# The last batch of a style stage: x kept in a buffer of its own, its sums moved, pairs in two PSUM buffers

## The diff under test

From pair (8, 1) of the last batch on, every second pair is rescored into the first half of `ps_a` and not into `ps_s`, and PE waits for the exponentials of the pair before the last one, not of the last one. After the step, PE does the two blocks of sums first and then the two blocks of values. The last batch's x goes into a part of `xc` (the projections' input buffer, unused by then), and is loaded near the begin of the last step. ACT takes two of the four sums over x ahead of the copy of the exponentials' sums, and two after the rough reciprocals; `recip_count` on DVE goes ahead of the reciprocals' refinement. All later uses of the last batch's x read the new buffer.

```diff
+    FIRST_TURN = (8, 1)
+    LAST_FILL = (6, "max")
+    def in_turns(s, i, last, any_i=0):
+        return last and (s, i) >= FIRST_TURN and (any_i or i == 1)
     def has_scores(s, kind):
...
         xf = sb("xf", [P, CT, T])
+        x_last = xc[:, 0, :, :]
         work = sb("work", [P, CT, T])
...
                         move_moments(b - 1, 3)
+                    if tail == 2:
+                        sp.wait_ge(xc_lo_made, 2 * (B - 1))
+                        sp.wait_ge(keep_b_made, B - 1)
+                        load_final(b, x_last)
                     if tail < 2:
...
                         store(b - 1)
+                    if late and tail < 2:
                         sp.wait_ge(stored, DMA * b)
...
                 step(B - 1, 1, tail=2)
-                keep_x(B - 1)
+                keep_x(B - 1, x=x_last)
                 instance_stats(B - 1)
...
-                def exp_pair(b, s, i, first=False):
+                def exp_pair(b, s, i, first=False, last=False):
                     hg, m = s // 2, s % 2
...
                         act.wait_ge(weighed, HG * b + hg - 1)
-                    nc.scalar.activation(probs[:, hg % 2, 2 * m:2 * m + 2, i, :], ps_s[:, :, :], ACT.Exp,
+                    nc.scalar.activation(probs[:, hg % 2, 2 * m:2 * m + 2, i, :],
+                                         ps_a[:, 0, :, :] if in_turns(s, i, last) else ps_s[:, :, :], ACT.Exp,
                                          scale=SCALE).then_inc(exped, 1)
...
                 step(B - 1, 1, "last")
-                copy_raw(B - 1, GROUPS - 1)
+                for n in range(2):
+                    sums(B - 1, n, x=x_last)
                 copy_den(B - 1)
...
                 rough_recip(B - 1)
+                copy_raw(B - 1, GROUPS - 1)
+                for n in range(2, 4):
+                    sums(B - 1, n, x=x_last)
                 write_recips(B - 1)
                 place_recips(B - 1)
-                for n in range(4):
-                    sums(B - 1, n)
                 for t in range(CT):
...
                 step(B - 1, 1, "last", tail=2)
+                recip_count(B - 1)
                 newton_in(B - 1)
...
                 keep_recips(B - 1)
-                recip_count(B - 1)
-                normalise(B - 1)
+                normalise(B - 1, x_last)
                 for t in range(CT):
...
-                def rescore_pair(b, par, s, i, first=False):
+                def rescore_pair(b, par, s, i, first=False, last=False):
                     hg, m = s // 2, s % 2
...
                     if not (first and s == 0 and i == 0):
-                        pe.wait_ge(exped, PAIRS * b + 2 * s + i)
+                        pe.wait_ge(exped, PAIRS * b + 2 * s + i - in_turns(s, i, last, 1))
+                    if last and (s, i) == FIRST_TURN:
+                        pe.wait_ge(turn_read, turn(b, LAST_FILL) + 1)
                     for e in range(2):
-                        ins = nc.tensor.matmul(ps_s[:, e, :],
+                        ins = nc.tensor.matmul(ps_a[:, 0, e, :] if in_turns(s, i, last) else ps_s[:, e, :],
                                                k_stack[64 * e:64 * e + K_MAX, par, j, col:col + P],
...
-                def weigh(b, hg, i, is_sum, par, first=False):
+                def weigh(b, hg, i, is_sum, par, first=False, waits=False):
                     g, half = hg // 2, hg % 2
-                    if not is_sum:
+                    if not is_sum or waits:
                         pe.wait_ge(exped, PAIRS * b + 4 * hg + 3 + i)
...
                 step(B - 1, 1, "last")
-                for i in range(2):
-                    for is_sum in range(2):
-                        weigh(B - 1, HG - 1, i, is_sum, 1)
+                for is_sum in (1, 0):
+                    for i in range(2):
+                        weigh(B - 1, HG - 1, i, is_sum, 1, waits=True)
```

More of the change, by code:

```diff
@@ L1803, in move_moments, with load_final @@
                                      ).then_inc(moments_moved[g % 2], DMA)
-                def load_final(b):
-                    sp.dma_start(xf[:, :, :], x_v[b]).then_inc(xf_loaded, DMA)
+                def load_final(b, dst=xf):
+                    sp.dma_start(dst[:, :, :], x_v[b]).then_inc(xf_loaded, DMA)
                     sp.dma_start(keep_b8[:, :], keep[b].broadcast_to([P, T])).then_inc(keep_b_loaded, DMA)
@@ L1868, in _ @@
                     sp.wait_ge(finished, B + t)
-                    sp.dma_start(out_v[B - 1][:, t, :], xf[:, t, :]).then_inc(stored, DMA)
+                    sp.dma_start(out_v[B - 1][:, t, :], x_last[:, t, :]).then_inc(stored, DMA)
                 sp.wait_ge(stored, DMA * (B + 1))
@@ L1903, in square_v, with keep_x @@
                                             v, v, ALU.mult).then_inc(vv_made, 1)
-                def keep_x(b, first=False):
+                def keep_x(b, first=False, x=xf):
                     n_keep_b_loaded = counted_to(pool, DMA * (b + 1))
@@ L1916, in keep_x @@
                     pool.wait_ge(xf_loaded, DMA * (b + 1))
-                    nc.gpsimd.tensor_tensor(xf[:, :, :], xf[:, :, :],
+                    nc.gpsimd.tensor_tensor(x[:, :, :], x[:, :, :],
                                             keep_b[:, :].unsqueeze(1).to_broadcast([P, CT, T]), ALU.mult
@@ L2036, in rough_recip, with sums @@
                     nc.scalar.activation(rough[:, :], rough[:, :], ACT.Exp, scale=-1.0).then_inc(rough_made, 1)
-                def sums(b, n, first=False):
+                def sums(b, n, first=False, x=xf):
                     t, is_square = n // 2, n % 2
@@ L2045, in sums @@
                         act.wait_ge(summed, 4 * b + n)
-                    nc.scalar.activation(junk[:, :], xf[:, t, :], (ACT.Copy, ACT.Square)[is_square],
+                    nc.scalar.activation(junk[:, :], x[:, t, :], (ACT.Copy, ACT.Square)[is_square],
                                          accum_out=(sum_x, sum_xx)[is_square][:, t:t + 1]).then_inc(summed, 1)
@@ L2078, in step @@
                         if kind != "pre":
-                            exp_pair(b, s, 0, first)
+                            exp_pair(b, s, 0, first, kind == "last")
                         if has_max(s, kind):
@@ L2086, in step @@
                         if kind != "pre":
-                            exp_pair(b, s, 1, first)
+                            exp_pair(b, s, 1, first, kind == "last")
                         for key in extras_of(s, kind):
@@ L2237, in recip_count, with normalise @@
                     nc.vector.reciprocal(small[:, RCNT, 0:1], count[:, :]).then_inc(counted, 1)
-                def normalise(b):
+                def normalise(b, x=xf):
                     dve.wait_ge(rstd_made, b + 1)
@@ L2242, in normalise @@
                     for t in range(CT):
-                        nc.vector.tensor_scalar(xf[:, t, :], xf[:, t, :], small[:, MEAN, t:t + 1],
+                        nc.vector.tensor_scalar(x[:, t, :], x[:, t, :], small[:, MEAN, t:t + 1],
                                                 small[:, RSTD, t:t + 1], ALU.subtract, ALU.mult
@@ L2279, in last_together @@
                     dve.wait_ge(rooted, B + t)
-                    nc.vector.tensor_tensor(xf[:, t, :], xf[:, t, :], work[:, t, :], ALU.mult
+                    nc.vector.tensor_tensor(x_last[:, t, :], x_last[:, t, :], work[:, t, :], ALU.mult
                                             ).then_inc(styled, 1)
                     dve.wait_ge(styled, B + t)
-                    nc.vector.tensor_tensor(xf[:, t, :], xf[:, t, :], mean[:, t, :], ALU.add
+                    nc.vector.tensor_tensor(x_last[:, t, :], x_last[:, t, :], mean[:, t, :], ALU.add
                                             ).then_inc(finished, 1)
@@ L2464, in step @@
                         if kind != "pre":
-                            rescore_pair(b, par, s, 0, first)
+                            rescore_pair(b, par, s, 0, first, kind == "last")
                         if has_scores(s, kind):
@@ L2471, in step @@
                         if kind != "pre":
-                            rescore_pair(b, par, s, 1, first)
+                            rescore_pair(b, par, s, 1, first, kind == "last")
                         if has_scores(s, kind):
```

## The program it belongs to

```python
q = einsum('oc,bct->bot', Wq, x) + bq          # k, v from kv in the same way
attn = softmax(einsum('bhqd,bhdk->bhqk', q * scale, k))    # masked by kv_mask
mean = einsum('bhqk,bhkd->bhqd', attn, v)
ex2 = einsum('bhqk,bhkd->bhqd', attn, v * v)
std = sqrt(relu(ex2 - mean * mean))
xm = x * m                                     # m: mask of positions
mu = sum(xm) / n_valid                         # per channel
var = sum(xm * xm) / n_valid - mu * mu
out = ((xm - mu) / sqrt(relu(var) + EPS) * m * std + mean) * m
```

## Where the time went without the edit

| what | us |
|---|---|
| median of 3 runs | 1819.24 (1817.93 to 1825.03) |
| profiled execution: time, span | 1819.37, 1817.6 |
| rescoring of the last batch's pair (8, 1) begins | 1761.11 |
| root of the batch before with its two table loads, ACT | 1772.61 to 1776.26 |
| last pair's exponentials end, ACT | 1789.88 |
| last four blocks of weighing begin, PE | 1789.63, 1790.49, 1791.35, 1792.21 |
| copy of the sums of exponentials begins, ACT | 1793.32 |
| sums over x, ACT | 1800.85 to 1803.84 |
| statistics of x, POOL | 1803.98 to 1806.04 |
| last DVE instruction ends | 1814.34 |

### Profiler output for the unedited kernel

How to read it: one execution, slowest core, us unless ns; L and a number is a source line. 1 busy time by engine, 2 the same in 40 slices (tenths; PEclk the granted TensorE clock), 3 DMA queues, 4 the chain that set the end, 5 groups by cost and what they waited for, 6 DMA issues and landing times. The chain is left out here.

```text
span 1817.6 us, 32721 instructions
## 1 busy us (share of the span) xinstructions
PE 1610.0 (89%) x11072; PEld 1111.4 (61%) x11072; DVE 1169.2 (64%) x2301; ACT 965.8 (53%) x2062; POOL 322.3 (18%) x336
## 2 busy tenths in 40 slices
PE   5889999989899999779999999948999899899993
PEld 5777777777777777668888888823333333323320
DVE  5777777798888888764222222347787777768762
ACT  3666666676666666552111111204576566666674
POOL 3011111121111111112222222210121302212112
PEclk9899999999999999979999999967999999999997
DMA  6344444465444444522111012263465466546511
GB/s 214 72 101 102 105 104 103 114 165 141 113 120 117 117 119 107 158 106 87 36 36 35 35 35 67 93 122 100 126 155 145 116 167 137 139 125 168 120 58 60
DMA packets 139761, 197.30 MB, mean 109 GB/s; under 512 B 20432, under 2 KB 72280, under 8 KB 139640
## 3 DMA queue, kind: packets, MB, share of 16 engines
q1 hardware_dynamic: 134280, 181.05, 38.4%
q0 software_dynamic: 3024, 10.23, 1.8%
q10 hardware_dynamic: 2336, 4.46, 0.7%
HBM read 93.75 MB, written 42.73 MB: 75 GB/s over the span
## 5 line engine op out<-in xcount | busy, mean ns | idle before, releaser
L2171 DVE TENSOR_REDUCE style_mx<-style_ps_a 128x2 f32<-128x1024 f32 x256 | 308.7, 1221 | 54.3 <-PE style_ps_a L2400 52.3
L2013 ACT ACTIVATE style_probs<-style_ps_s 128x1024 f32<-128x1024 f32 x256 | 261.4, 1021 | 137.8 <-PE style_ps_s L2424 120.8
L453 ACT ACTIVATE attn_sc<-attn_sc,attn_neg_max 128x256 f32<-128x256 f32 x512 | 254.3, 503 | 79.5 <-DVE attn_neg_max L614 78.3
L614 DVE CUSTOM_DVE_ANT_0 attn_sc<-attn_sc,attn_mask_add 128x256 f32<-128x256 f32 x512 | 210.8, 467 | 18.4 <-DVE attn_sc L603 0.2
L1183 DVE TENSOR_TENSOR mlp_g_lo<-mlp_g,mlp_g_hi 128x512 fp32r<-128x512 f32 x64 | 53.9, 842 | 261.3 <-POOL mlp_g_hi L1071 261.3
L1132 ACT ACTIVATE mlp_g<-mlp_ps_h,mlp_b_col 128x256 f32<-128x256 f32 x128 | 53.7, 471 | 289.0 <-PE mlp_ps_h L1249 289.0
L463 ACT ACTIVATE attn_probs_t<-attn_ps_t 128x1024 f32<-128x1024 f32 x128 | 130.8, 1022 | 138.8 <-PE attn_ps_t L829 138.6
L2424 PEld LDWEIGHTS style_ps_s<-style_q_stack,style_k_stack 51*128 51x128 f32 x512 | 48.7, 186 | 237.2 <-ACT style_probs L2013 204.6
L2424 PE MATMUL style_ps_s<-style_q_stack,style_k_stack 51*128 51x512 f32 x512 | 130.4, 506 | 37.2 <-ACT style_probs L2013 24.9
L829 PE MATMUL attn_ps_t<-attn_ident,attn_sc 128*128 128x128 f32 x1024 | 140.3, 282 | 23.8 <-ACT attn_probs_t L463 23.8
L603 DVE TENSOR_TENSOR attn_sc<-attn_ps_s,attn_mask_mul 128x1024 f32<-128x1024 f32 x128 | 155.6, 1216 | 0.1
(11 more groups left out here) (211 smaller groups left out, 3462.6 us busy)
## 6 DMA issues: line engine op xcount, KB each, us to landing
attn_q_stack<-attn_qk_hi SPq DMA_DIRECT2D x256, 64.0 KB, 2.0
attn_k_stack<-attn_qk_hi SPq DMA_DIRECT2D x240, 64.0 KB, 2.0
style_qk_rows<-style_qk_hi SPq DMA_DIRECT2D x28, 512.0 KB, 3.0
style_q_stack<-style_qk_rows SPq DMA_DIRECT2D x32, 384.0 KB, 6.7
style_k_stack<-style_qk_rows SPq DMA_DIRECT2D x32, 384.0 KB, 9.4
attn_q_stack<-attn_qk_lo SPq DMA_DIRECT2D x128, 64.0 KB, 2.0
x<-attn_x_res SPq DMA_DIRECT2D x16, 512.0 KB, 3.0
attn_k_stack<-attn_qk_lo SPq DMA_DIRECT2D x120, 64.0 KB, 2.0
```

Source lines behind the costliest of these rows:

```text
L453: nc.scalar.activation(sc[:, u % NS, h, t, :], sc[:, u % NS, h, t, :], ACT.Exp, bias=neg_max[:, u % NS, h, t:t + 1], scale=-1.0, accum_out ...
L614: nc.vector.tensor_tensor_reduce(out=sc[:, s, h, t, :], in0=sc[:, s, h, t, :], in1=mask_add[:, t, :], scale=-1.0, scalar=3e38, op0=ALU.add ...
L2013: nc.scalar.activation(probs[:, hg % 2, 2 * m:2 * m + 2, i, :], ps_s[:, :, :], ACT.Exp, scale=SCALE).then_inc(exped, 1)
L2171: nc.vector.tensor_reduce(mx[:, 2 * (m % 2) + i, m // 2 % 4::4], ps_a[:, half_of(b, key), :, :], axis=AX.X, op=ALU.max).then_inc(turn_read, 1)
```

## Expected

It took the one-buffer handshake between PE and ACT as bound, then the reciprocals' landing in the tail: 5.0 + 3.5 = 8.5 us, 10 if PE keeps its clock, so about 9; predicted 1810.0 us, range 1806.5 to 1814.0.

## Measured

The changed kernel takes 1810.01 us as a median of 8 runs (1806.97 to 1819.8), the kernel before 1817.78 us in its 8 runs beside it (1813.58 to 1825.03). The two medians stand 7.8 us apart. The profiled execution took 1810.12 us with a span of 1808.3 us.

The account below looks back on a forecast made before the run.

Parts of the forecast that it names:

- The handshake with one buffer sets the pace: Second half of last step: PE rescores only after the last exponentials end, ACT idles 0.59 us per pair; 15 pairs freed.
- PE needs about 1.29 us for a pair: Pairs of the last step: 0.43 us from rescoring to weighing plus 0.86 between blocks, against 1.61 us a pair.
- the 5.0 forecast: Gain up to the last exponentials: about 2.3 us before the root's end, 2.7 us more from eight pairs after it.
- Slow blocks behind the root cost 1.5 us: Behind the root PE idles, then a block took 1.76 us, not 1.06, at a lower clock; 1.5 us allowed.
- The fear that slow blocks would last through the remaining pairs: Strongest way to no change: low clock, PE-bound blocks at 1.7 us eat the second buffer's gain; some 5 us left, 1814.
- PE, idling less, may keep its clock: Upside case: the gain is 10 us instead of 8.5 if PE, idling less, keeps its clock.
- Sums' products first bring the copy of the sums 1.7 us forward: Tail: copy of the sums comes two blocks earlier, 1.7 us; two sums over x fit into the wait.
- x's sums leave the path, and the landing of the reciprocals is the new limit: Tail: spread reciprocals land 5.66 us after issue, at 1805.2, 1.8 us before the first scaling's 1807.0; tail gains 3.5 us.
- The early load of x meets no late wait: Last batch's x, loaded early: claimed to meet no late wait; no size of its own given.
- the call of more than half a per cent: Whole kernel: faster by over 0.5% given 0.51, within 0.5% 0.46, slower 0.03.
- the sum said 8.5: Whole change: 5.0 us up to the last exponentials plus 3.5 us in the tail; everything after the scaling unchanged.

## Review

### Why the total came out as predicted, and which terms were off

The main cause: two independent halves of about the same size. With the second PSUM buffer alone (old tail put back) the kernel took 1814.4 us, 5.1 us below the one before (0.9972, interval 0.9955 to 0.9989); with the new tail alone (one buffer again) 1814.44 us, 4.9 us below (0.9973, 0.9956 to 0.999). Both together took 1810.01 us, 9.8 us below (0.9946, 0.993 to 0.9962). That agrees with the product, 0.9945, but each interval is some 6 us wide; the profiles say it more closely: the pairs gain 3.7 us alone and 3.6 together with the tail, the tail 3.6 us alone and 3.1 together. Named by their waits: PE no longer waits for ACT before each pair of the last batch's second half (27.94 us from pair (7, 1) to the last exponentials, 31.56 before), and the sums over x no longer stand between the reciprocals and the first scaling (14.04 us from the last exponentials to it, 17.12 before).

Point by point:

- The handshake with one buffer sets the pace, 0.59 us of ACT's idle time before each pair: right. With two buffers a pair takes 1.42 us and not 1.61.
- PE needs about 1.29 us for a pair: too small, and the term that was mis-sized. It was summed from 0.43 us between a rescoring and its block and 0.86 us between blocks of weighing that follow each other. A block that is followed by a rescoring holds PE for 1.0 us (a rescoring began at 1780.73, its block at 1781.15, the next rescoring at 1782.15). Twelve such cycles lie on the path, seven up to the root and five behind it, so an estimate is 12 x (1.42 - 1.29) = 1.6 us. That is about what was missing: the pairs saved 3.6 us in the profiled execution (31.56 - 27.94), and 3.7 us with the old tail, not the 5.0 forecast (1.3 of 2.3 up to the root's end, 2.4 of 2.7 behind it). Up to the root a few tenths have another cause, which the forecast did not have: PE's wait of 0.54 us for a DMA ahead of pair (8, 0). With a wait of 0.37 us there (old tail) that stretch took 16.51 us, and 16.36 and 16.39 us in the two kernels without one, against 16.69. The Trainium skill, TensorEngine Tiling, Key Properties, says that a change of the tiling mode drains the engine. The two kinds of matmul differ in shape (128 rows by 32 columns, 51 by 128), and 0.86 against 1.0 us agrees with that, but no run here tried it by itself.
- Slow blocks behind the root cost 1.5 us: right. With the gap behind the root filled by work that nobody reads, the stretch behind the root took 9.74 us instead of 11.25, at a granted clock of 1.00 (2.4 GHz) where it had been 0.62 (part of the stretch at 1.2 GHz). The fear that slow blocks would last through the remaining pairs, leaving 1814 us, did not come true: two blocks were slow (1.93 and 1.32 us), the next took 1.06 us.
- PE, idling less, may keep its clock (10 us): wrong. PE's gap shrank from 3.21 to 1.99 us and the clock fell to its lower level all the same, with blocks of 1.93 us where 1.06 is usual; only the filled gap kept it up. The Trainium skill, TensorE: Matmul & The Clock Gate, Part 1, says that idle time lowers the clock to half and activity brings it back; the blocks of 1.93 us after the gap and of 1.06 us without it agree in direction.
- Sums' products first bring the copy of the sums 1.7 us forward: right (1.72 us after the last exponentials, 3.44 before). It is worth that only with x out of the way: alone it took 0.96 us off the tail, where a DVE step of the refinement ran beside POOL's product over the late x and took 1.46 us, not 0.69 (one profile).
- x's sums leave the path, and the landing of the reciprocals is the new limit: right, in place and nearly in size. With x moved alone the tail fell from 17.12 to 14.72 us; in the changed kernel DVE waits 5.3 us for the landing. The tail gained 3.1 us and not 3.5: the reciprocals' write took 2.58 us and not 2.07, with the moves of the moments under way beside it. With one buffer the same tail took 13.56 us, since the spreading landed 5.14 us after its issue. With the moves issued behind the write, the write took 2.11 us, and the spreading landed 6.46 us after its issue, not 5.61.
- The early load of x meets no late wait: right up to the root, where the stretch is the same with it as without it (17.98 and 17.95 us, one buffer). Behind the root the two kernels with one buffer and the early x are 1.0 us longer than the two with one buffer and the late x (14.6 against 13.6); whether x has to do with it stays open, and the kernels with two buffers show no such difference (11.25 and 11.30 us with it, 11.33 without).

That the total met the forecast of 1810.0 us so closely is in part luck. The forecast took some 9 us from 1819.24, the median of three runs; the eight runs beside the changed kernel put the one before at 1817.78. And the call of more than half a per cent is not settled: the ratio says 0.54%, its interval runs from 0.38 to 0.70%, and the medians alone give 0.43%. From pair (7, 1) to the first scaling the two profiled executions differ by 48.68 - 41.98 = 6.7 us, where the sum said 8.5. The other 2.6 us between those executions lie ahead of the last batch's second half, in instructions that the change does not touch: the copy of the sums of the seventh batch begins at 1738.69 before and 1736.13 after. In the six other kernels, all the same up to there, it begins anywhere from 1731.31 to 1738.39. So a single profile says nothing on 2.6 us there, and whether any of it belongs to the change stays open; the timed interval (6.9 to 12.7 us) begins just above the 6.7 us that the stretches show. The halves, too, were timed at more (5.1 and 4.9 us) than their stretches show (3.7 and 2.6), inside their intervals.

### What to carry to other kernels

When a second buffer takes a handshake away, the new pace is the other engine's whole cycle, and it has to be read with the change of work in it: 0.86 us between equal blocks became 1.0 us before another kind of matmul, and by the estimate above most of what the forecast had too much went there. In a tail, look for the chain that ends next: here moving x's sums away alone gained 2.4 us, up to the landing of the reciprocals, and 3.1 us with an earlier write. And what moves into a free place on one engine (the copy of the moments) may start a DMA that meets the one on the path.

### What the runs showed of the hardware that was not expected

A gap of 1.99 us on PE was followed by the lower clock in the three two-buffer profiles that had it, with blocks of 1.32 to 1.93 us; 1.2 us of matmuls of no use inside it, leaving 0.86 us idle, kept the clock at 1.00. A DVE product of 512 columns took 1.46 us beside a POOL product over SBUF and 0.69 us without it (one profile); the reverse stands in two others, where a POOL product of two columns that began 0.02 us after a DVE step of the refinement took 0.72 us, against 0.20 to 0.24 us in the other six. A write of 32 KB by DMA took 2.57 to 2.59 us in the three kernels with two moves of 128 KB issued about 1.7 and 1.15 us ahead of it, and 2.07 to 2.11 us in the five where the moves lay further ahead or behind it.
